# A list of knots for each block in place of a line: 384 block-knots in 22 hinges instead of 400 in 23

## What was changed

The blocks of each hinge no longer come from a sloped line (slope 0.61 of the columns, and 63 as the upper end) but from a list with one entry for each of the 32 blocks.

```diff
+KNOTS = (3, 4, 5, 6, 7, 8, 9, 10, 11, 12, 13, 13, 14, 15, 16, 17, 18, 19, 20, 21, 22, 21, 19, 17, 15, 13, 11, 9, 7, 5, 3, 1)
+
+
 def hinge_blocks():
     out = []
-    l = 1
-    while True:
-        a0 = next((a for a in range(BLOCKS) if 0.61 * PER * (a + 1) + 0.3 > RISE * a + l), BLOCKS)
-        a1 = (TMAX - 1 - l) // RISE
-        if a0 > a1:
-            return out
-        out.append((l, a0, a1 + 1))
-        l += 1
+    for l in range(1, max(KNOTS) + 1):
+        has = [a for a in range(BLOCKS) if KNOTS[a] >= l]
+        out.append((l, has[0], has[-1] + 1))
+    return out
```

## What the kernel has to compute

```python
G = sigmoid(sim)                              # sim = q k^T / 8, 1024 x 1024
P = flip(cumsum(flip(G, -1), -1), -1)         # sum of the gates from a key to the end
P = minimum(P, T_MAX - 1)                     # T_MAX = 64
E = einsum('bnc,ct->bnt', q, pos_emb)         # 64 entries for each query
w = P - floor(P)
sim = sim + w * E[ceil(P)] + (1 - w) * E[floor(P)]
attn = softmax(sim, -1); out = attn @ v
```

## The kernel as it stood

| | before |
|---|---|
| median of 3 runs | 4662.23 us |
| profiled execution, its own time | 4667.7 us |
| its span in the trace | 4666.1 us |
| TensorE matmul busy | 3908.3 us (84%) |
| VectorE busy | 3604.2 us (77%) |
| ScalarE busy | 2427.8 us (52%) |
| hinge products, L1088 | 1184.4 us in 736 instructions |
| hinge adds, L1093 | 1186.1 us in 736 instructions |
| row maxima, L1104 | 600.3 us in 512 instructions |
| mean granted TensorE clock | 0.891 |

### One profiled run, no edit

The page is one execution under the profiler, slowest core; times in us unless marked ns, Lnnn a source line. Parts: engine busy times, 40 slices in busy tenths (PEclk is TensorE's granted clock), DMA queues, the critical chain, the costliest instruction groups (busy, mean ns, idle before and its releaser), DMA issues. The chain is left out here.

```text
span 4666.1 us, 54800 instructions
## 1 busy us (share of the span) xinstructions
PE 3908.3 (84%) x21448; PEld 2462.8 (53%) x21448; DVE 3604.2 (77%) x3280; ACT 2427.8 (52%) x4159; POOL 191.8 (4%) x212
## 2 busy tenths in 40 slices
PE   7998458988999998999989898999898875199991
PEld 3433335555555565555556555565655554056661
DVE  3667399999999999999999999999999974000002
ACT  3455236666666666666666666666666653011110
POOL 2000000000000000000000000000000000500005
PEclk9999778988999989899989999998989986599996
DMA  2000200000000000000000000000000000222213
GB/s 58 1 9 10 69 8 5 5 5 5 5 19 4 6 6 5 5 18 6 4 7 5 5 10 13 7 5 5 5 5 10 1 3 1 80 83 72 72 45 117
DMA packets 86671, 94.20 MB, mean 20 GB/s; under 512 B 19936, under 2 KB 75168, under 8 KB 86432
## 3 DMA queue, kind: packets, MB, share of 16 engines
q1 hardware_dynamic: 76576, 61.53, 4.3%
q0 software_dynamic: 9856, 29.37, 1.9%
HBM read 61.52 MB, written 29.36 MB: 19 GB/s over the span
## 5 line engine op out<-in xcount | busy, mean ns | idle before, releaser
L1093 DVE TENSOR_TENSOR f<-f,tmp 128x2480 f32<-128x2480 f32 (+21 forms) x736 | 1186.1, 1611 | 25.3
L1088 DVE SCALAR_TENSOR_TENSOR tmp<-p,tab 128x2480 f32<-128x2480 f32 (+21 forms) x736 | 1184.4, 1609 | 15.7
L896 ACT ACTIVATE exT<-bank 128x512 f32<-128x512 f32 x1024 | 544.3, 608 | 290.5 <-PE bank L718 290.5
L704 PE MATMUL score<-k,q 64*128 64x512 f32 x2048 | 605.5, 711 | 83.0 <-DVE f L1093 82.1
L718 PE MATMUL bank<-ident,ex 128*128 128x128 f32 x4096 | 542.9, 278 | 123.3 <-ACT exT L896 105.7
L1104 DVE TENSOR_REDUCE nmx<-sx 128x1 f32<-128x1024 f32 x512 | 600.3, 1208 | 51.8 <-ACT sx L904 47.5
L911 ACT ACTIVATE ex<-sx,nmx 128x1024 f32<-128x1024 f32 x512 | 582.0, 1143 | 43.6 <-DVE nmx L1104 43.6
L904 ACT ACTIVATE sx<-score 128x1024 f32<-128x1024 f32 x512 | 509.6, 1022 | 121.6 <-PE score L707 120.8
L718 PEld LDWEIGHTS bank<-ident,ex 128*128 128x128 f32 x4096 | 449.5, 142 | 221.8 <-issue 183.2
L732 PE MATMUL pv<-exT,values 128*64 128x256 f32 x4096 | 472.4, 384 | 6.9 <-DVE prod L1115 6.2
L704 PEld LDWEIGHTS score<-k,q 64*128 64x128 f32 x2048 | 218.0, 221 | 325.0 <-issue 299.6
(11 more groups left out here) (171 smaller groups left out, 4204.5 us busy)
## 6 DMA issues: line engine op xcount, KB each, us to landing
w<-in_L_ffn_w SPq DMA_DIRECT2D x16, 1024.0 KB, 11.0
x<-sorted_rows SPq DMA_DIRECT2D x8, 1024.0 KB, 6.3
sorted_results<-y POOLq DMA_DIRECT2D x8, 1024.0 KB, 11.2
turned_rows<-hT SPq DMA_DIRECT2D x4, 1024.0 KB, 4.3
saved_rows<-rows SPq DMA_DIRECT2D x1, 4096.0 KB, 13.9
hT<-turned_rows SPq DMA_DIRECT2D x4, 1024.0 KB, 5.4
wqk<-in_L_attn_Wq SPq DMA_DIRECT2D x32, 128.0 KB, 2.2
wqk<-in_L_attn_Wkv SPq DMA_DIRECT2D x32, 128.0 KB, 2.4
```

The costliest lines, as they stand in the source:

```text
L704: last = nc.tensor.matmul(score[e][:, h * HB:(h + 1) * HB], qp[at, t * P:(t + 1) * P], kp[at, h * HB:(h + 1) * HB], start=True, stop=(h == 1))
L896: nc.scalar.activation(exT[:, e, 4 * h:4 * h + 4, t % 2 * P:(t % 2 + 1) * P], w[:, :].rearrange("p (k q) -> p k q", k=4), ACT.Copy).then_i ...
L1088: chain.link(nc.vector.scalar_tensor_tensor(line.rearrange("p (c r) -> p c r", r=PER), p2[:, a0:a1, :, :].rearrange("p a t r -> p (a t) r" ...
L1093: last = nc.vector.tensor_tensor(part, part, line, ALU.add)
```

## On the chip

Change in run time: -0.34%.

| | before | after |
|---|---|---|
| median | 4663.82 us (7 runs) | 4650.17 us (7 runs) |
| ratio | | 0.9966, 95% interval 0.9954 to 0.9977 |
| span in the trace | 4666.1 us | 4648.6 us |
| VectorE busy | 3604.2 us | 3514.4 us |
| hinge instructions, both lines | 2370.5 us in 1472 | 2273.5 us in 1408 |

The kernel is 13.7 us faster by the medians, a third of a per cent. The profiled execution of the kernel before took 4667.7 us, 4 us above its median, so the 17.5 us between the two spans hold some of the spread of the runs. The hinges really cost 97.0 us less (2370.5 - 2273.5), what had been worked out, and the general stage did not run. The time did not follow.

The account below looks back on a forecast made before the run. The prediction took VectorE as the limit of the attention stage: 3.0 us less per pair, 97 us over 32 pairs, gives 4565 us. With a fifth given back in new waits, 77 us saved, it forecast 4585 us, range 4561 to 4632.

Parts of the forecast that it names:

- What is removed: 16 blocks of 80 elements from each of two hinge instructions, on VectorE: 3.0 us per pair, 97 us over 32 pairs.
- What sets the pace: In the attention stage VectorE is the limit, busy 109.92 of 112 us, with TensorE 101.95 and ScalarE 73.73.
- The fifth lost to new waits: In the attention stage a fifth of the gain is given back in new waits: 77 us saved, 4585 us.
- the copied score at the turn of a pair: VectorE's second score copy, already late at one tile, falls in the slot that loses 0.5 us of hinges.
- portion 4: Drops from three hinges to two, 3.4 us less, in the tile slot where TensorE also has four banks of gate sums.
- The portions: Groups of hinges on VectorE; only the one that drops from three hinges to two, 3.4 us less, was named.
- TensorE taking over as the limit, or its clock falling: Weaker rival in the attention stage: either one leaves less than 15 us of gain; no chance of its own stated.
- The guard: Limits of blocks 11 and up fall by up to 2; one query above runs the general stage, about 120,000 us; 7%.

## Afterwards

### Why the prediction was wrong

The main cause of the small gain: in the attention stage the loop of TensorE and ScalarE (TensorE's matmuls and its waits until ScalarE has read one of three banks) takes 100.7 us per head pair by itself, at the clock that it was granted, and the kernel before took no more than 100.9 us (the mean of pairs 6 to 26), so that under 1 us per pair was there to be gained. With another 13.2 us per pair of VectorE's work left out (hinges 14 to 21) the two-pair period stayed at 201.39 us, against 201.40 us before and 201.39 us after the change. Cuts in the loop itself did move it: with those hinges left out too, half of the projections' matmuls left out brought the pair to 95.98 us, and the check of the sums taken off ScalarE brought it to 98.98 us.

- **What is removed** was forecast as 3.0 us per pair and 97 us in all, from the cost of an element and of a pair of instructions. The hinge instructions fell from 2370.5 to 2273.5 us, 97.0 us. Right.
- **What sets the pace** is the step that failed. The prediction called VectorE the limit since it is busy 98% of the stretch, took TensorE's 91% for slack, and let a fifth of the gain be lost in new waits. Of TensorE's 9%, nearly all was waits for ScalarE to free a bank: 205 us of the 2500 us between 1000 and 3500 us, beside 2273.5 us of matmuls. That is the same loop, not room to spare. Only 17.3 us were waits for VectorE's hinges. Carried over to the 31 periods, 17.3 us in 24.8 pairs make 22 us, and the span fell by 17.5 us. That the two are so near is luck: in 18 pairs of the middle the waits for the hinges fell by 12.5 us (13.6 to 1.1) and the time by nothing (1812.63 and 1812.74 us), and the gain came at the two ends of the stage. Over the whole kernel TensorE's waits for the hinges fell by 27.8 us (82.1 to 54.3), while its matmuls took 4.3 us more and its transposes waited 7.1 us more for ScalarE; that leaves 16.4 us. Nor was VectorE the busiest throughout: the page of the kernel before has it at nine tenths up to about 3730 us, and at seven and four tenths in the last two slices of the attention stage.
- **The fifth lost to new waits** was of the right kind and far too small: VectorE waited 67.6 us more in the same stretch, 2.7 us of the 3.0 us per pair. Of the two places named, the copied score at the turn of a pair was right; at portion 4 no wait appeared, but at the maxima of tile 6.
- **The portions**, the eight groups in which the hinges are laid between the maxima, were named as one source of waits. They are not the cause. With the new hinges in the old portions the kernel took 4646.7 us (4650.17 with the new ones) and the same period.
- **TensorE taking over as the limit, or its clock falling**, was named as a weak rival, with less than 15 us left. It is what happened: 13.7 us. TensorE and its hand-overs had been at the limit already, beside VectorE. With one of two chunks of the projections left out, so that TensorE has less to do, the same change of hinges is worth 93.0 us (4685.05 and 4592.09 us), which shows that VectorE's saving is real and hidden by TensorE's loop. The clock had a part too. In the 18 pairs in which nothing was gained VectorE's work fell by 49.3 us and the 10083 matmuls took 10.5 us longer (1647.50 and 1658.00 us), at a mean clock of 0.91 in place of 0.92: that is most of the 12.5 us by which TensorE's waits for the hinges fell. And the 100.7 us of TensorE's loop contain 18.8 us per pair at half clock (37.5 us in two pairs). No run held the clock, so it stays open whether the loop would be the limit at the full clock too.
- **The guard**, called the strongest way to a slower kernel, did not fire under its lower limits (a sum of 60 in 100 columns at one block, was 62): a general stage of the size that the prediction gave, 120,000 us, would be seen in any time.

The Trainium skill, "Perfetto Trace Analysis", section "Optimization Strategies", advises to look at what TensorE is idle for and to speed up the engines that block it. Here that reading points the right way where the busy shares did not: TensorE's idle time named ScalarE for about 205 us and VectorE for 17.3 us of the same 2500 us. In the changed kernel another 13.2 us per pair taken from VectorE brought none, and with that work gone 1.6 us per pair taken from ScalarE brought 1.7 us per pair.

### What to carry to other kernels

Before a gain on the busiest engine is counted, add up for each other engine its busy time and its waits for partners other than that one: if the sum is nearly as long as the stage, what can be gained at once is only the rest, its waits for the engine that gets faster, and here even these 13.6 us in 18 pairs did not come back. Look too at whether the third engine waits for the one that gets faster; here it hardly did, 3.1 us in 2500. An engine at 91% whose gaps are all hand-overs with a third engine is as much a limit as one at 98% without gaps. Where two loops are equally long, a cut in one shows nearly nothing until the other is cut too, so the two should be tried together. Here the cut on VectorE alone brought 14 us, the cut on TensorE alone cost 22 us, and both together brought 71 us.

### What the runs showed of the hardware

In this case the clock fell after short waits on TensorE. In the changed kernel the granted clock is 1.00 up to each of two places where TensorE waits for a bank, and then close to its lower level of 0.5 (1.2 of 2.4 GHz) for most of the next 9 us, although TensorE is busy again. The rows are the stretch with the gap and the stretch behind it, twice (the column after the five engines is the clock):

```profile
2022.00:2026.00 4.00, 3.05 (x22) 2.31 (x20) 3.93 (x3) 4.00 (x8) 0.00 (x0) 1.00 0.00 0
2028.00:2037.00 9.00, 8.19 (x40) 6.26 (x42) 8.86 (x8) 2.11 (x5) 0.00 (x0) 0.57 0.01 2
2050.00:2055.00 5.00, 2.94 (x21) 1.97 (x20) 4.59 (x5) 4.97 (x11) 0.00 (x0) 1.00 0.00 0
2057.00:2066.00 9.00, 8.36 (x54) 5.93 (x56) 8.73 (x10) 5.38 (x11) 0.52 (x1) 0.64 0.00 0
```

The Trainium skill, "TensorE: Matmul & The Clock Gate", section "A second HAM failure mode: psum-queue depth-cycling", describes a kernel that cycles through PSUM banks, pauses briefly between groups of matmuls and is throttled again and again; this trace agrees, with waits for a bank of 0.83 to 2.06 us ahead of the two falls. Not every short wait was followed by a fall: those of 0.47 and 0.68 us for ScalarE at 1999.73 and 2001.62 us were not.

What the lower clock costs can be read from eight score matmuls of the same kind, the first row at the full clock and the second at the lower one:

```profile
2048.85 1.99 PE L703 MATMUL score<-k,q 64*128 64x512 f32 x8
2035.81 3.76 PE L703 MATMUL score<-k,q 64*128 64x512 f32 x8
```

The kernel before itself ran between 4652.84 us at a mean clock of 0.894 and 4705.57 us at 0.882 in one round, far more apart than the change. Whether the clock made those runs long, or the longer waits made the clock low, they do not show.

Two things were not expected and are not explained. Three kernels whose VectorE work in two pairs is 197.45, 191.97 and 165.54 us have the same period to 0.01 us, though the mean clock of the two pairs is 0.92 in the first and 0.91 in the others. And the kernel before got slower, not faster, when TensorE had less to do, by 22 us.
